# Fewer and reordered semaphore waits, and turned maxima in half as many transfers, in an attention and channel-mix kernel on eight cores

## What was changed

Four things change. Waits that an earlier step on the same engine has already waited for are left out. Where a step has several waits, their order is changed. The turned maxima are laid out run by run, each run with its own transpose into the same bank, with both head pairs in one row, so that a transfer takes two head pairs at once: 4 transfers in place of 8 for a unit of range 0, and 2 in place of 4 for the others. `max_turned` has two slots in place of four, and its copy waits for the transfers of two units before. The reuse of `halves` no longer waits for the constant rows of the keys.

```diff
-MAX_ROWS = 2 * 2 * 2
-MINI_ROWS = 2 * 2
+RUN_ROWS = 2 * 2
+TURNED_SLOTS = 2
...
-        max_parts = sb("max_parts", [P, MAX_SLOTS, MAX_ROWS + MINI_ROWS], F16)
-        max_turned = sb("max_turned", [MAX_ROWS + MINI_ROWS, MAX_SLOTS, P], F16)
+        max_parts = sb("max_parts", [P, MAX_SLOTS, 3, RUN_ROWS], F16)
+        max_turned = sb("max_turned", [RUN_ROWS, TURNED_SLOTS, 2, 3 * RS], F16)
...
             if which != "q" and which >= HSLOTS:
-                wait_bands(eng, which - HSLOTS)
+                part = part_of[which - HSLOTS]
+                eng.wait_ge(low_placed[part], 16 * 2)
+                eng.wait_ge(high_placed[part], 16 * 4)
...
-            return 16 * (8 if R == 0 else 4)
+            return 16 * (4 if R == 0 else 2)
...
                     for e in range(2):
-                        for x in range(2):
-                            to = queries[64 * e + KX:64 * e + KX + 2, 2 * (g % 2) + x, g // 2]
-                            sp.dma_start(to[:, RS * 2 * R:RS * (2 * R + 2)].rearrange("k (r q) -> k r q", q=RS),
-                                         max_turned[4 * e:4 * (e + 1), slot, RS * x:RS * (x + 1)]).then_inc(m_loaded[unit(R, g)], 16)
-                            if R == 0:
-                                sp.dma_start(to[:, QM:QS], max_turned[MAX_ROWS + 2 * e:MAX_ROWS + 2 * (e + 1), slot, RS * x:RS * (x + 1)])\
-                                    .then_inc(m_loaded[unit(R, g)], 16)
+                        to = queries[64 * e + KX:64 * e + KX + 2, 2 * (g % 2):2 * (g % 2) + 2, g // 2]
+                        turned = max_turned[2 * e:2 * e + 2, unit(R, g) % TURNED_SLOTS]
+                        sp.dma_start(to[:, :, RS * 2 * R:RS * (2 * R + 2)], turned[:, :, 0:2 * RS]).then_inc(m_loaded[unit(R, g)], 16)
+                        if R == 0:
+                            sp.dma_start(to[:, :, QM:QS], turned[:, :, 2 * RS:3 * RS]).then_inc(m_loaded[unit(R, g)], 16)
... ScalarE
                     _, j, k = step
-                    act.wait_ge(ones_ready, 6 + j + 1)
                     act.wait_ge(work_ready, u + 1)
+                    if k == 0:
+                        act.wait_ge(ones_ready, 6 + j + 1)
...
-                    if R:
-                        act.wait_ge(m_loaded[unit(R - 1, g)], m_loads(R - 1))
-                    nc.scalar.copy(max_turned[0:n, slot], bank[0:n].bitcast(F16)[:, 0:P]).then_inc(max_turned_ready, 1)
+                    if unit(R, g) >= TURNED_SLOTS:
+                        R0, g0 = UNITS[unit(R, g) - TURNED_SLOTS]
+                        act.wait_ge(m_loaded[unit(R0, g0)], m_loads(R0))
+                    to = max_turned[:, unit(R, g) % TURNED_SLOTS, :, 0:RS * runs].rearrange("p x (r q) -> p x r q", r=runs)
+                    turned = bank[0:RUN_ROWS].bitcast(F16)[:, 0:P * runs].rearrange("p (r x q) -> p x r q", r=runs, x=2)
+                    nc.scalar.copy(to, turned).then_inc(max_turned_ready, 1)
...
-                        _, R0, g0, b0, _ = score_steps[s - PSLOTS]
+                        _, R0, g0, b0, h0 = score_steps[s - PSLOTS]
                         if b0 < 0:
                             act.wait_ge(work_ready, unit_of["mini_pv", g0] + 1)
-                        else:
+                        elif h0 == 0:
                             act.wait_ge(values_done, number["pv", R0, g0, b0] + 1)
...
                     act.wait_ge(values_done, number["pv", R, g, len(BLOCKS[R]) - 1] + 1)
-                    if R:
+                    if R and g == 0:
                         act.wait_ge(work_ready, unit_of["ctx_turn", R - 1, 0, GROUPS] + 1)
... TensorE
-                    if which != 0:
+                    if which != 0 and c == 0:
                         pe.wait_ge(scaled, number["scale", which] + 1)
...
-                    pe.wait_ge(wT_ready, number["wturn", name] + 1)
-                    pe.wait_ge(xT_ready, number["xturn", which, NC - 1] + 1)
+                    if oc == 0:
+                        pe.wait_ge(xT_ready, number["xturn", which, NC - 1] + 1)
+                    if oc == 0 and which in ("q", 0):
+                        pe.wait_ge(wT_ready, number["wturn", name] + 1)
...
-                    pe.wait_ge(wT_ready, number["wturn", "wv"] + 1)
-                    pe.wait_ge(xT_ready, number["xturn", j, NC - 1] + 1)
+                    if k == 0:
+                        pe.wait_ge(xT_ready, number["xturn", j, NC - 1] + 1)
+                    if (j, k) == (0, 0):
+                        pe.wait_ge(wT_ready, number["wturn", "wv"] + 1)
...
-                    nc.tensor.transpose(own_bank(u)[0:n].bitcast(F16)[:, 0:P], max_parts[:, unit(R, g) % MAX_SLOTS, 0:n], eye_h[:])\
-                        .then_inc(work_ready, 1)
+                    bank = own_bank(u)
+                    for r in range(len(runs_of(R))):
+                        last = nc.tensor.transpose(bank[0:RUN_ROWS].bitcast(F16)[:, P * r:P * (r + 1)],
+                                                   max_parts[:, unit(R, g) % MAX_SLOTS, r], eye_h[:])
+                    last.then_inc(work_ready, 1)
...
                     s = number[step]
-                    pe.wait_ge(m_loaded[unit(R, g)], m_loads(R))
                     if s >= 2:
 
                         pe.wait_ge(probs_ready, s - 1)
                     else:
                         for early_step in before_scores[2 * s:2 * s + 2]:
                             wait_released(pe, early_step)
+                    if (b, h) == (0, 0):
+                        pe.wait_ge(m_loaded[unit(R, g)], m_loads(R))
```

More of the change, by code:

```diff
@@ L481, in keys_of @@
             return keys[head_rows(e), 2 * (g % 2) + x, first // T, g // 2, first % T:first % T + width]
-        def max_columns(R):
-            return MAX_ROWS + (MINI_ROWS if R == 0 else 0)
         def m_loads(R):
-            return 16 * (8 if R == 0 else 4)
+            return 16 * (4 if R == 0 else 2)
         def main_parts(slot):
-            return max_parts[:, slot, 0:MAX_ROWS].rearrange("p (e n r) -> p e n r", e=2, n=2)
+            return max_parts[:, slot, 0:2].rearrange("p r (e n) -> p e n r", e=2)
         def mini_parts(slot):
-            return max_parts[:, slot, MAX_ROWS:].rearrange("p (e n) -> p e n", e=2)
+            return max_parts[:, slot, 2].rearrange("p (e n) -> p e n", e=2)
         block = ctx.enter_context(nc.Block())
@@ L710, in _ @@
                     _, R, g = step
-                    slot, n = unit(R, g) % MAX_SLOTS, max_columns(R)
+                    runs = len(runs_of(R))
                     act.wait_ge(work_ready, u + 1)
-                    if R:
-                        act.wait_ge(m_loaded[unit(R - 1, g)], m_loads(R - 1))
-                    nc.scalar.copy(max_turned[0:n, slot], bank[0:n].bitcast(F16)[:, 0:P]).then_inc(max_turned_ready, 1)
+                    if unit(R, g) >= TURNED_SLOTS:
[4 more added lines that the diff above has]
+                    nc.scalar.copy(to, turned).then_inc(max_turned_ready, 1)
                 elif kind == "score":
@@ L719, in _ @@
                     w = 2 * MC if b < 0 else block_width(R, b)
+                    act.wait_ge(scores_ready, s + 1)
                     if s == 0:
                         act.wait_ge(pow_ready, 2)
-                    act.wait_ge(scores_ready, s + 1)
                     if s >= PSLOTS:
-                        _, R0, g0, b0, _ = score_steps[s - PSLOTS]
+                        _, R0, g0, b0, h0 = score_steps[s - PSLOTS]
                         if b0 < 0:
                             act.wait_ge(work_ready, unit_of["mini_pv", g0] + 1)
-                        else:
+                        elif h0 == 0:
                             act.wait_ge(values_done, number["pv", R0, g0, b0] + 1)
@@ L897, in _ @@
                         nc.vector.tensor_scalar(one_minus_mu[:], mu[:], -1.0, 1.0, ALU.mult, ALU.add)
+                    dve.wait_ge(work_ready, u + 1)
                     dve.wait_ge(xq_loaded[t], 16)
-                    dve.wait_ge(work_ready, u + 1)
                     nc.vector.tensor_tensor(x2[0:p], bank[0:p, 0:D], xq[0:p, number[step] % 2], ALU.add).then_inc(x2_ready, 1)
@@ L964, in attn_half @@
                 p = tokens_of(attn[1])
-                pe.wait_ge(late_loaded, 16 * len(late_w))
                 pe.wait_ge(back_ready, sum(step[0] == "back" for step in plan[0:plan.index(("back", attn[1], c, c + 1)) + 1]))
@@ L1026, in _ @@
                 elif kind == "project_mini":
-                    pe.wait_ge(wT_ready, number["wturn", "wq"] + 1)
                     pe.wait_ge(xT_mini_ready, 1)
@@ L1068, in _ @@
                     _, R, g = step
-                    n = max_columns(R)
                     pe.wait_ge(max_parts_ready, unit(R, g) + 1)
-                    nc.tensor.transpose(own_bank(u)[0:n].bitcast(F16)[:, 0:P], max_parts[:, unit(R, g) % MAX_SLOTS, 0:n], eye_h[:])\
-                        .then_inc(work_ready, 1)
+                    bank = own_bank(u)
[3 more added lines that the diff above has]
```

(4 more changed lines are left out.)

## The computation

```python
def attn(x, wq, wk, wv, wo):                 # x: (1, 4096, 256), 16 heads of 16
    q, k, v = x @ wq.T, x @ wk.T, x @ wv.T   # each split into heads
    scores = jnp.einsum('bhqd,bhkd->bhqk', qh, kh) / jnp.sqrt(d_k)
    scores = jnp.where(causal, scores, -10000.0)
    ctx = jnp.einsum('bhqk,bhkd->bhqd', softmax(scores), vh)
    return merge_heads(ctx) @ wo.T

def ffn(x, W_r, W_k, W_v, mu_r, mu_k):
    x_prev = shift_by_one_token(x)
    xr = mu_r * x + (1.0 - mu_r) * x_prev
    xk = mu_k * x + (1.0 - mu_k) * x_prev
    return sigmoid(xr @ W_r) * (square(relu(xk @ W_k)) @ W_v)

x = x + attn(layernorm(x), wq, wk, wv, wo)
x = x + ffn(layernorm(x), W_r, W_k, W_v, mu_r, mu_k)
```

## Baseline

| | |
|---|---|
| median of 3 runs | 342.79 us (338.82 to 366.79) |
| span of the profiled execution, slowest core | 339.7 us |
| spans of the 8 cores | 334.8 to 339.7 us |
| instructions | 15506 |
| PE busy | 308.0 us (91%) |
| PE weight load busy | 212.1 us (62%) |
| DVE busy | 249.8 us (74%) |
| ACT busy | 215.5 us (63%) |
| POOL busy | 72.9 us (21%) |
| chain that ended last | PE 70%, DVE 10%, issue 7%, DMA 5%, ACT 5% |

### Profiler output for the unedited kernel

How to read it: one execution, slowest core, us unless ns; L and a number is a source line. 1 busy time by engine, 2 the same in 40 slices (tenths; PEclk the granted TensorE clock), 3 DMA queues, 4 the chain that set the end, 5 groups by cost and what they waited for, 6 DMA issues and landing times.

```text
span 339.7 us, 15506 instructions; the slowest of 8 cores (334.8 to 339.7 us)
## 1 busy us (share of the span) xinstructions
PE 308.0 (91%) x6776; PEld 212.1 (62%) x6776; DVE 249.8 (74%) x538; ACT 215.5 (63%) x317; POOL 72.9 (21%) x213
## 2 busy tenths in 40 slices
PE   8759999999999998999798999899998898878995
PEld 8335665556767764666556666566776666665773
DVE  2697289987757797889688798888998888960022
ACT  1324443436757684686566777788787787878932
POOL 5189345631312102021100101010102001010010
PEclk9979999999979999999999999999999999999999
DMA  6997799783140000014000000000000000000000
GB/s 172 265 207 182 116 136 199 110 174 64 50 77 18 4 7 17 2 34 88 17 4 19 5 5 4 2 5 4 19 4 17 7 2 4 4 5 13 8 4 15
DMA packets 10274, 17.76 MB, mean 52 GB/s; under 512 B 2410, under 2 KB 5434, under 8 KB 10186
## 3 DMA queue, kind: packets, MB, share of 16 engines
q1 hardware_dynamic: 9040, 14.23, 19.4%
q0 software_dynamic: 1024, 2.47, 4.3%
q10 hardware_dynamic: 144, 0.07, 0.1%
HBM read 9.02 MB, written 0.53 MB: 28 GB/s over the span
## 4 chain that ended last, share of the span: by engine, by line
PE 70%; DVE 10%; issue 7%; DMA 5%; ACT 5%; POOL 2%; SPq 1%; POOLq 0%; ACTq 0%; DVEq 0%
PE ctx_ps L1134 19%; PE banks L1059 14%; PE banks L1100 10%; PE banks L1041 9%; PE banks L1022 8%; DVE row_max L873 7%; DMA values<-core_x 4%; PE banks L1181 4%; ACT probs L730 4%; PE banks L1008 1%; PE banks L1200 1%; DVE bn L787 1%; PE banks L972 1%; POOL shared L619 1%; PE banks L1071 1%
## 5 line engine op out<-in xcount | busy, mean ns | idle before, releaser
L873 DVE TENSOR_REDUCE row_max<-banks 128x1 f32<-128x512 f32 x288 | 181.0, 683 | 28.1 <-PE banks L1059 20.4
L730 ACT ACTIVATE probs<-banks,pow_out 128x1008 f32<-128x1008 f32 (+3 forms) x164 | 162.3, 1034 | 36.4 <-PE banks L1100 34.2
L1134 PE MATMUL ctx_ps<-probs,values 128*32 128x126 f32 (+1 forms) x2656 | 86.1, 266 | 5.4 <-issue 4.9
L1059 PE MATMUL banks<-keys,queries 59*64 59x512 f16 (+3 forms) x704 | 86.4, 359 | 3.2 <-DVE shared L929 1.1
L1134 PEld LDWEIGHTS ctx_ps<-probs,values 128*32 128x32 f32 x2656 | 64.5, 110 | 22.8 <-issue 19.8
L1100 PE MATMUL banks<-queries,keys 59*64 59x126 f16 (+1 forms) x2656 | 69.0, 215 | 5.6 <-ACT probs L730 2.6
L1100 PEld LDWEIGHTS banks<-queries,keys 59*64 59x64 f16 x2656 | 52.5, 107 | 18.0 <-issue 11.5
L665 POOL TENSOR_SCALAR_AFFINE_SELECT probs<-probs 62x126 f32<-62x126 f32 x64 | 18.7, 293 | 146.8 <-ACT probs L730 146.3
L1059 PEld LDWEIGHTS banks<-keys,queries 59*64 59x64 f16 x704 | 28.2, 105 | 30.1 <-DVE row_max L873 14.9
L1041 PE MATMUL banks<-wvT,shared 128*128 128x256 f32 x128 | 33.4, 392 | 0.7 <-DVE row_max L873 0.6
L1022 PE MATMUL banks<-shared,wkT 128*128 128x512 f32 x64 | 30.9, 622 | 0.6 <-ACT shared L689 0.3
(11 more groups left out here) (122 smaller groups left out, 232.2 us busy)
## 6 DMA issues: line engine op xcount, KB each, us to landing
values<-core_x SPq DMA_DIRECT2D x8, 512.0 KB, 13.7
keys<-halves SPq DMA_DIRECT2D x32, 128.0 KB, 5.4
keys<-halves POOLq DMA_DIRECT2D x16, 128.0 KB, 4.9
keys<-core_key_rows SPq DMA_DIRECT2D x16, 88.0 KB
queries<-max_turned SPq DMA_DIRECT2D x64, 0.5 KB
shared<-core_xqp SPq DMA_DIRECT2D x1, 640.0 KB, 9.6
queries<-ctx_sb SPq DMA_DIRECT2D x4, 144.0 KB, 5.5
shared<-core_xq SPq DMA_DIRECT2D x4, 126.0 KB
```

Of the source, the lines that this page charges most:

```text
L730: nc.scalar.activation(probs[:, s % PSLOTS, :, 0:w], scores[:, 2 * (s % 2):2 * (s % 2) + 2, 0:w], ACT.Exp, scale=pow_out[:, 5:6]).then_inc ...
L873: nc.vector.reduce_max(row_max[:, slot, e, n, c:c + 1], bank, AXX).then_inc(max_done, 1)
L1059: last = nc.tensor.matmul(bank[head_rows(x, 64), at:at + w], queries_of(g, x, e, slice(RS * r, RS * (r + 1))), keys_of(g, x, e, T * c, w), ...
L1134: last = nc.tensor.matmul(ctx_ps[32 * i:32 * i + 32, first:TQ], values[:, v0:v0 + 32], probs[:, slots[x], e, at:at + TQ - first], start=(k ...
```

## Expected

TensorE was taken to set the pace, with at most about 19 us idle to win. The terms -3 - 1 - 1.5 + 3 = -2.5 us from about 340 us gave 337.5 us, range 332.5 to 343 us.

## Timing with the edit

Change in run time: -2.5%.

| | before | after |
|---|---|---|
| median of the runs | 342.51 us (5 runs) | 332.4 us (5 runs) |
| profiled execution, slowest core | 339.7 us | 330.5 us |
| instructions | 15506 | 15200 |
| PE busy | 308.0 us (91%) | 306.1 us (93%) |

After takes 0.9752 of the time of before (95% interval 0.9711 to 0.9793): the kernel is 2.5% faster. In a later series the ratio was 0.974 (0.9654 to 0.9825).

What follows compares the result with a forecast made beforehand.

Steps and rivals of the forecast that it cites:

- TensorE sets the pace: Where the change acts, TensorE is the bound: busy 224.7 of 244 us in attention, at most about 19 us idle to win.
- half of the two issue terms: TensorE's issue time ahead of value products (4.9 us) and of scores (1.2 us): dropped waits give back half, 3 us.
- 1 us through earlier exponentials: TensorE's 2.6 us of waiting for the exponentials: dropping waits makes them come earlier, a gain of 1 us.
- 1.5 us through the transfers: Turned maxima transfers fall from 80 to 40, freeing 24 us of SyncE queue; the one wait on them gains 1.5 us.
- The 20 transposes at 3 us: On TensorE, 36 transposes instead of 16; each takes 0.22 us, of which 0.15 us shows, costing 3 us.
- The two slots in place of four: Slots for the turned maxima: should hold nobody up, as the copies come many microseconds apart; no time counted.
- The strongest way to the other side: On TensorE, waits fully hidden and transposes costing 0.3 us apiece: about 346 us; slower by over 2% had chance 0.07.

## Looking back

### Why the prediction was right on the direction and short on the size

**Main cause.** The kernel is 2.5% faster because TensorE no longer asks for the turned maxima in each score step. By this, 147 wait instructions in front of its score products are gone, and the wait that comes late, the one for the exponentials, is now carried by the first weight load of the step; it had been an instruction of its own. With that edit alone in the kernel before, the cores with a granted clock of 0.975 or more ("at full clock" below) took 329.6 us in place of 337.7, as much of a gain as the whole change brings on such cores (328.8 in place of 337.0 on another chip). With the old waits put back into the kernel after, they took 339.1.

The time came back inside groups of matmuls. TensorE's code is loaded as it runs, in packets of 16 KB, which hold some 256 instructions. In the kernel before, TensorE stood still in the middle of groups, and from 170 us on all 59 such holes of 0.2 us or longer on the 8 cores were at two neighbouring places of the 256. I read this as TensorE having run out of code. The next packet began to load 165 instructions (2.9 us) ahead of need in the kernel before and begins 211 (3.5 us) ahead in the kernel after. The time in such holes from 170 us on fell from 4.2 to 1.1 us (medians of the cores), and two more of 1.16 and 0.64 us are gone at 160 to 165 us on core 0.

**The forecast as a whole** was 337.5 us, 2.5 us below a start of 340, with a range of 332.5 to 343 us and a chance of 0.22 for faster by over 2%. The direction came, and faster by over 2% came. The size was three times the forecast: 8.2 us by the cores at full clock, and the median of 332.4 us stands at the low edge of the range.

**That TensorE sets the pace** held. It was busy 91% of the span before and 93% after; the gain is idle time of TensorE that went (31.7 us to 24.4 us on the slowest cores).

**The waits, taken as half of the two issue terms, 3 us,** is the term that was mis-sized: the waits of the score steps alone brought 8.1 us. The prediction took the 4.9 and 1.2 us that the table of waits puts down to issue as all there was and halved them; the gain is more than both together. It reasoned that nearly all waits were met long before and pass while the engine still streams. That is so for the waits that went. But the late wait that stayed had been an instruction of its own because of them, and with both, the next packet of code loaded later, which is paid in the middle of a group. The chain of work in the trace of before had shown it: "issue" of 1.16 us behind the sixth of 32 value products, a place where the program waits for nothing. This group took 2.53 us in place of 1.00, a loss of 1.53 us that is more than the gap of 1.16 us that is listed, as the matmuls next to the gap also come late.

**1 us through earlier exponentials, 1.5 us through the transfers:** the wait for the turned maxima fell from 1.5 to 0.4 us on core 0, so about 1.1 us of that wait went, and the transfers did fall from 80 to 40. The wait of the score products for the exponentials fell from 2.6 to 2.0 us there. But with transfers, transposes and ScalarE's waits as after, and only the score waits as before, cores took 339.1 us against 337.7 for the kernel before. So together these parts gain nothing: they cost some 1.4 us beside the old score waits, and nothing that can be seen beside the new ones. ScalarE's waits were not tried by themselves.

**The 20 transposes at 3 us** cost less: matched start by start on core 0, the interval around the transposes grew by 0.11 us in the four units of range 0, which have two added ones each, and by 0.06 (median) in the other twelve, which have one, about 1.1 us in sum, or 54 ns for each added one against the 0.15 us of the prediction.

**The two slots in place of four** held nobody up: ScalarE's copies of the maxima had no wait on a transfer in the profile. Each of these 16 copies takes longer in its new layout, 362 ns in place of 250.

**The strongest way to the other side,** 346 us by hidden waits and transposes of 0.3 us, missed in both its halves: the waits were not hidden, and an added transpose cost 54 ns.

**The order of the two waits** is worth 4.0 us by itself. In the kernel after, with the wait for the maxima put back into every score step, cores at full clock took 339.1 us with the late wait as an instruction of its own and 335.1 with the late wait on the weight load, at the same number of instructions. The Trainium skill, page "Perfetto Trace Analysis", sections "Sequencer-only Instruction (DRAIN, etc)" and "Tensor Engine Instruction (MATMUL, LD_WEIGHTS)", says that an instruction that only the sequencer handles holds it until its semaphore is there, while a matmul or a weight load is pushed into a wait queue and the sequencer reads on. The 4.0 us between the two orders agree with this. What a long met wait in every score step costs comes on top of it: 335.1 us against the 328.8 of the kernel after, measured on another chip, on which the kernel before took 0.7 us less.

**What stays open** is how a met wait in front of the score products makes the next packet load later, when 80 more of them in front of the value products don't (327.9 us). The packet sizes, places and lead times are shown; what triggers a load isn't. That TensorE stands still for want of code is a reading of these places and times, and no run took the loading away.

### What to carry to other kernels

Where several waits stand in front of one instruction, look in the trace which of them became an instruction of its own; ask for the late one so that the working instruction carries it (here that was the one asked for first), and leave out those that an earlier step has settled. Look in the chain for issue time in the middle of a group of equal matmuls: it is no wait of the program, and neither the number of waits nor the table of waits gave its price here. Size such a term by how much longer the broken groups take than whole ones (2.53 against 1.00 us here), not by the gap alone.

### What was not expected of the hardware

The same kind of hole, in the middle of a group and at the same place of the 256 instructions of a packet, grew at one point in the kernel after. The chain of core 0 at 95 us, after:

```profile
95.21 0.99 PE ctx_ps L1139 x30
96.20 1.79 issue
97.99 0.40 PE ctx_ps L1139 x2
```

Before, on core 0, the issue gap in this stretch was 0.40 us (at 96.70). After, all 8 cores have this hole, of 1.79 to 2.89 us. On core 5 it was 2.73 us long. There the packet began to load at 95.5 us, when TensorE was about to stop (95.6), and TensorE went on at 98.3, 2.8 us behind the packet's start. Here TensorE stood still for just as long as the packet took to be of use. What followed is seen in the windows of that core:

```profile
95.00:99.00 4.00, 1.27 (x28) 0.63 (x24) 0.94 (x2) 0.82 (x2) 0.58 (x2) 0.84 0.22 34
99.00:103.00 4.00, 4.00 (x95) 3.00 (x96) 2.15 (x4) 1.59 (x3) 0.80 (x2) 0.50 0.07 20
103.00:107.00 4.00, 4.00 (x49) 2.47 (x47) 1.16 (x4) 2.74 (x6) 1.16 (x5) 0.50 0.07 20
```

The granted clock, the third number from the end, fell to 0.50, which is the lower of the two levels (1.2 GHz), behind the gap. It fell on five of the 8 cores, behind gaps of 2.05 to 2.73 us, and stayed at 1.00 on the other three, behind gaps of 1.79, 2.34 and 2.89 us, so the length of the gap alone doesn't decide. A hole in the code supply can thus cost twice, once by itself and once through the clock. The Trainium skill, page "TensorE: Matmul & The Clock Gate", section "What's actually happening", has the engine return to half its rate behind idle time; the 0.50 on core 5 agrees, and the 1.00 on core 1 behind 2.89 us shows that not every such gap brings it. With this hole filled, I estimate that the gain would have been larger by a part of these 2 to 3 us; no run shows it.
